# Expert outputs stored by token instead of gathered by token, in a two-layer transformer with experts

**Profiler page.** One profiled execution on the slowest core, in us unless ns is written; L12 is line 12 of the kernel. 1 busy time (PEld: TensorE's weight loads), 2 busy tenths in 40 slices (PEclk: granted clock), 3 DMA queues, 4 the chain that ended last, 5 costly groups with the idle time before them and its releaser, 6 DMA issues. The chain is left out here.

```text
span 2411.9 us, 44702 instructions
## 1 busy us (share of the span) xinstructions
PE 2020.5 (84%) x12912; PEld 1194.9 (50%) x12913; DVE 1528.1 (63%) x3338; ACT 1323.5 (55%) x3127; POOL 579.1 (24%) x624
## 2 busy tenths in 40 slices
PE   4599989989999979999224899999999999995991
PEld 4367666666767656666122333343343334332770
DVE  5588777877778752222354977877777787860332
ACT  1256556555655545656101376777677677774440
POOL 0333343433434311111555003000300210000115
PEclk6799999999999999999656799999999999998995
DMA  8000000000100011111210000000000000001112
GB/s 269 26 18 17 17 26 23 17 18 17 30 19 17 17 45 39 39 38 39 74 36 9 1 1 9 1 2 1 10 1 2 1 10 1 1 1 74 44 44 75
DMA packets 53803, 67.99 MB, mean 28 GB/s; under 512 B 9313, under 2 KB 42977, under 8 KB 52962
## 3 DMA queue, kind: packets, MB, share of 16 engines
q1 hardware_dynamic: 43618, 45.03, 5.9%
q0 software_dynamic: 9984, 20.47, 2.9%
HBM read 41.35 MB, written 24.12 MB: 27 GB/s over the span
## 5 line engine op out<-in xcount | busy, mean ns | idle before, releaser
L1256 DVE TENSOR_REDUCE a_halfmax<-ps 128x2 f32<-128x1024 f32 x512 | 601.6, 1220 | 133.8 <-PE ps L1143 131.9
L1366 ACT ACTIVATE a_probT<-ps 128x512 f32<-128x512 f32 x1024 | 544.7, 601 | 248.1 <-PE ps L1196 247.1
L1196 PE MATMUL ps<-a_qm,a_padded 64*128 64x512 f32 x1024 | 362.5, 446 | 28.5 <-ACT a_padded L1319 17.9
L536 ACT ACTIVATE a_prob<-a_masked,a_negmax 128x256 f32<-128x256 f32 (+1 forms) x512 | 249.2, 488 | 209.0 <-DVE a_negmax L467 209.0
L1196 PEld LDWEIGHTS ps<-a_qm,a_padded 64*128 64x128 f32 x1024 | 160.0, 186 | 328.9 <-ACT a_probT L1366 275.7
L1143 PE MATMUL ps<-a_padded,a_qs 64*128 64x512 f32 x1024 | 284.1, 475 | 44.4 <-DVE a_halfmax L1256 24.5
L357 PE MATMUL ps<-a_xnb,a_w_qk 128*128 128x512 f32 x512 | 257.2, 628 | 36.8 <-DMA a_w_qk<-in_qkv 19.8
L1206 PE MATMUL ps<-a_probT,a_vaug 128*32 128x512 f32 x2048 | 275.0, 609 | 0.7 <-ACT a_probT L1366 0.7
L316 POOL TENSOR_TENSOR a_qk<-a_rope 128x512 f32<-128x512 f32 x128 | 163.3, 1288 | 339.5 <-DVE a_rope L450 338.5
L809 POOL DMA_DIRECT2D rows_out<-e_y x120 | 64.7, 539 | 653.9 <-DVE e_y L894 316.8
L467 DVE CUSTOM_DVE_ANT_0 a_masked<-ps,mask 128x256 f32<-128x256 f32 (+1 forms) x512 | 176.8, 399 | 9.2 <-PE ps L380 9.2
(11 more groups left out here) (186 smaller groups left out, 3229.3 us busy)
## 6 DMA issues: line engine op xcount, KB each, us to landing
a_w_qk<-in_qkv SPq DMA_DIRECT2D x16, 512.0 KB, 3.6
e_xt<-rows_in SPq DMA_DIRECT2D x120, 64.0 KB, 1.8
rows_out<-e_y POOLq DMA_DIRECT2D x120, 64.0 KB, 1.8
rows_in<-n_zeros SPq DMA_DIRECT2D x1, 4864.0 KB, 28.9
up<-in_up SPq DMA_DIRECT2D x2, 2048.0 KB, 14.4
down<-in_down SPq DMA_DIRECT2D x2, 2048.0 KB, 7.4
rows_in<-n_zeros SPq DMA_DIRECT2D x1, 2816.0 KB, 38.6
x<-in_x SPq DMA_DIRECT2D x8, 256.0 KB, 5.6
```

The costliest lines, as they stand in the source:

```text
L536: nc.scalar.activation(prob[:, m % 2, h, keys(m)], masked[:, m % 2, h, keys(m)], ACT.Exp, bias=negmax[:, m % 2, h:h + 1], scale=-1.0, accu ...
L1196: nc.tensor.matmul(line_bank(n), padded[rows, k % G, HEADS[i] % 2, kt * P:(kt + 1) * P], qm[rows, k % 2, qc * CH:(qc + 1) * CH], start=Tru ...
L1256: nc.vector.tensor_reduce(halfmax[:, k % 2, t, pair::2, c], banks, AX.X, ALU.max, negate=True).then_inc(dve_free, 1)
L1366: nc.scalar.activation(probT[:, u % NPB, :], line_bank(n), ACT.Exp, scale=HD1 ** -0.5).then_inc(line_free, 1)
```

**Old kernel.**

| what | value |
| --- | --- |
| time before, median of 3 runs | 2411.04 us (2407.93 to 2412.28) |
| profiled execution, its own time | 2413.67 us |
| span of the profiled execution | 2411.9 us |
| mean granted TensorE clock | 0.923 of full speed |
| busy PE, DVE, ACT, POOL | 2020.5, 1528.1, 1323.5, 579.1 us |
| packets of the software DMA queue (q0) | 9984, 20.47 MB |
| packets of the hardware DMA queue (q1) | 43618, 45.03 MB |

**Computes.**

```python
x = L0_attn_hidden_states
xn = _layernorm(x)
x = x + _L0_attn_ref(xn, ...) + _L0_ffn_ref(xn, ...)
xn = _layernorm(x)
x = x + _L1_attn_ref(xn, ...) + _L1_ffn_ref(xn, ...)

# _L0_ffn_ref: two experts of each token, weights made to sum to 1
for e in range(N_EXPERTS):
    gated = jax.nn.silu(flat @ Wg[e]) * (flat @ Wu[e])
    output = output + combine[:, e:e + 1] * (gated @ Wd[e])

# _L1_ffn_ref: one expert of each token, tokens past the capacity dropped
h = jax.nn.relu(jnp.einsum('ecm,emf->ecf', dispatched, w1) + b1[:, None, :])
expert_out = jnp.einsum('ecf,efm->ecm', h, w2) + b2[:, None, :]
combined = jnp.einsum('sec,ecm->sm', combine, expert_out)
```

**Modification.** Each row of the sorted buffer becomes 130 words: 128 values, the slot of the token in the output (k * 4096 + token) and its weight. The expert loop copies the two extra words of its tile aside as tags, multiplies the result by the weight while it moves it out of PSUM, and GpSimd stores it by an indirect store to its slot, so that the results lie in token order (empty slots of the sorted buffer carry an index out of bounds, and are not stored). The next activation load now waits for the tag copy. The second layer norm and `combine` read the results with plain loads, 256 KB each, and add them with one operation a chunk. The zero fill covers the wider buffers and, new, the results of layer 1, since dropped tokens write nothing. `Scatter` stages the rows with their two words, once for each k.

```diff
@@ layer_norm
+            for i in range(NC if plan else 0):
+                for k in range(top):
+                    sp.dma_start(got[:, k, tiles(i), :], rows[k, :, tiles(i), :]).then_inc(x_ready[i], 16)
             for dst, src in first:
                 sp.dma_start(dst, src).then_inc(first_loaded, 16)
             for dst, src in rest:
                 sp.dma_start(dst, src).then_inc(rest_loaded, 16)
             if zero:
-                sp.wait_ge(zero_ready, 1)
+                sp.wait_ge(zero_ready, 2)
             for dst in zero:
-                sp.dma_start(dst.rearrange("a p d -> p a d"), zeros[:, None, :].to_broadcast([P, dst.shape[0], D])).then_inc(rest_loaded, 16)
+                n, width = dst.shape[0], dst.shape[2]
+                sp.dma_start(dst.rearrange("a p d -> p a d"), zeros[:, None, 0:width].to_broadcast([P, n, width])).then_inc(rest_loaded, 16)
...
-            for t in range(NT if plan else 0):
-                for k in range(top):
-                    nc.gpsimd.indirect_dma_start(
-                        out=got[:, t, k, :], out_offset=None, in_=rows,
-                        in_offset=bass.IndirectOffsetOnAxis(ap=plan["gather"][:, k, t:t + 1], axis=0)).then_inc(x_ready[t // TC], 16)
+                pool.wait_ge(zero_ready, 1)
+                nc.gpsimd.memset(zeros[:, D:D + 1].bitcast(U32), NOWHERE).then_inc(zero_ready, 1)
...
-                dve.wait_ge(x_ready[i], 16 * TC * top if plan else 16)
+                dve.wait_ge(x_ready[i], 16 * max(top, 1))
                 for k in range(top):
                     if k:
-                        dve.wait_ge(added, (i * top + k) * TC)
-                    for t in range(i * TC, (i + 1) * TC):
-                        nc.vector.scalar_tensor_tensor(x[:, t, :], got[:, t, k, :], plan["weight"][:, k, t:t + 1], x[:, t, :],
-                                                       ALU.mult, ALU.add).then_inc(added, 1)
+                        dve.wait_ge(added, i * top + k)
+                    nc.vector.tensor_tensor(x[:, tiles(i), :], got[:, k, tiles(i), :], x[:, tiles(i), :], ALU.add).then_inc(added, 1)
@@ route: the computation of plan["gather"] goes (4 small operations in layer 0, 2 in layer 1)
@@ Scatter.step
         nc.gpsimd.tensor_copy(self.index[:], self.plan["scatter"][:, :, bass.ds(it * n, n)]).then_inc(self.staged, 1)
-        nc.gpsimd.tensor_copy(self.xn[:], self.xn_all[:, bass.ds(it * n, n), :]).then_inc(self.staged, 1)
-        pool.wait_ge(self.staged, ONE + it * 2 + 2)
+        nc.gpsimd.tensor_copy(self.xn[:, :, :, D].bitcast(U32), self.slots[:, 0:top, bass.ds(it * n, n)]).then_inc(self.staged, 1)
+        nc.gpsimd.tensor_copy(self.xn[:, :, :, D + 1], self.plan["weight"][:, :, bass.ds(it * n, n)]).then_inc(self.staged, 1)
+        for k in range(top):
+            nc.gpsimd.tensor_copy(self.xn[:, k, :, 0:D], self.xn_all[:, bass.ds(it * n, n), :]).then_inc(self.staged, 1)
+        pool.wait_ge(self.staged, ONE + (it + 1) * each)
@@ combine
+        @block.sync
+        def _(sp):
+            for c in range(NC):
+                sp.dma_start(got[:, tiles(c), :], rows[:, tiles(c), :]).then_inc(gathered[c], 16)
+            for c in range(NC):
+                sp.wait_ge(added, c + 1)
+                sp.dma_start(out_dram[:, tiles(c), :], x[:, tiles(c), :]).then_inc(stored, 16)
+            sp.wait_ge(stored, 16 * NC)
...
+            for c in range(NC):
+                dve.wait_ge(gathered[c], 16)
+                nc.vector.tensor_tensor(x[:, tiles(c), :], got[:, tiles(c), :], x[:, tiles(c), :], ALU.add).then_inc(added, 1)
@@ experts
-                    sp.wait_ge(x_turned, ONE + s + 1)
+                    sp.wait_ge(tagged, ONE + s + 1)
                     sp.dma_start(xt[:, j, :], rows_in[bass.ds(s, 1), :, :].rearrange("a p d -> p (a d)")).then_inc(x_loaded[j], 16)
...
+            pool.dma_start(y[:, 1, :], ident[:]).then_inc(y_stored[1], 16)
...
                     pool.wait_ge(y_kept, ONE + s + 2)
                     alone(pool)
-                    pool.dma_start(rows_out[bass.ds(s, 1), :, :].rearrange("a p d -> p (a d)"), y[:, j, :]).then_inc(y_stored[j], 16)
-                    pool.wait_ge(y_stored[j], (i * (UNROLL // 2) + at // 2 + 1) * 16)
+                    pool.wait_ge(y_stored[1 - j], (i * (UNROLL // 2) + (at + 1) // 2 + 1 - at % 2) * 16)
                     pool.sem_inc(y_free, 1)
+                    nc.gpsimd.indirect_dma_start(
+                        out=rows_out, out_offset=bass.IndirectOffsetOnAxis(ap=tag[:, j, 0:1], axis=0), in_=y[:, j, :], in_offset=None,
+                        bounds_check=last, oob_is_err=False).then_inc(y_stored[j], 16)
...
+                    dve.wait_ge(y_free, ONE + s)
+                    nc.vector.tensor_copy(tag[:, j, :], tags[:, (at + 1) % UNROLL, :]).then_inc(tag_ready, 1)
+                    dve.wait_ge(x_turned, ONE + s + 3)
+                    nc.vector.tensor_copy(tags[:, at, :], xt[:, j, D:D + 2].bitcast(U32)).then_inc(tagged, 1)
                     dve.wait_ge(y_ready, ONE + s + 1)
-                    dve.wait_ge(y_free, ONE + s)
-                    nc.vector.tensor_copy(y[:, j, :], ps[:, 6 + j, 0:D]).then_inc(y_kept, 1)
+                    dve.wait_ge(tag_ready, ONE + s + 1)
+                    nc.vector.tensor_scalar(y[:, j, :], ps[:, 6 + j, 0:D], tag[:, j, 1:2].bitcast(F32), None, ALU.mult).then_inc(y_kept, 1)
@@ build
-        rows_in = [nc.dram_tensor(f"rows_in{n}", [steps, P, D], F32).ap() for n, steps in enumerate((STEPS0, STEPS1))]
-        rows_out = [nc.dram_tensor(f"rows_out{n}", [steps, P, D], F32).ap() for n, steps in enumerate((STEPS0, STEPS1))]
+        rows_in = [nc.dram_tensor(f"rows_in{n}", [steps, P, RW], F32).ap() for n, steps in enumerate((STEPS0, STEPS1))]
+        rows_out = [nc.dram_tensor(f"rows_out{n}", [top * NT, P, D], F32).ap() for n, top in enumerate((2, 1))]
...
-                   pairs(["cos0", "sin0", "mask"] + weights0), rows_in, values_out=(t["bias0"], t["wo0"]))
+                   pairs(["cos0", "sin0", "mask"] + weights0), rows_in + rows_out[1:], values_out=(t["bias0"], t["wo0"]))
```

More of the change, by code:

```diff
@@ L32 @@
 HI, LO = 24, 25
+RW = D + 2
+NOWHERE = 1 << 20
 ONE = 1
@@ L81, in layer_norm @@
     var, rstd = sb(name + "var", [P, NT]), sb(name + "rstd", [P, NT])
-    zeros = sb(name + "zeros", [P, D])
+    zeros = sb(name + "zeros", [P, RW])
     top = plan["top"] if plan else 0
-    got = sb(name + "got", [P, NT, top, D]) if plan else None
+    got = sb(name + "got", [P, top, NT, D]) if plan else None
     x_ready = [sem(name + f"x_ready{i}") for i in range(NC)]
@@ L124, in measure @@
             def measure(i):
-                dve.wait_ge(x_ready[i], 16 * TC * top if plan else 16)
+                dve.wait_ge(x_ready[i], 16 * max(top, 1))
                 for k in range(top):
                     if k:
-                        dve.wait_ge(added, (i * top + k) * TC)
-                    for t in range(i * TC, (i + 1) * TC):
-                        nc.vector.scalar_tensor_tensor(x[:, t, :], got[:, t, k, :], plan["weight"][:, k, t:t + 1], x[:, t, :],
-                                                       ALU.mult, ALU.add).then_inc(added, 1)
+                        dve.wait_ge(added, i * top + k)
+                    nc.vector.tensor_tensor(x[:, tiles(i), :], got[:, k, tiles(i), :], x[:, tiles(i), :], ALU.add).then_inc(added, 1)
                 if plan:
-                    dve.wait_ge(added, (i + 1) * top * TC)
+                    dve.wait_ge(added, (i + 1) * top)
                 for t in range(i * TC, (i + 1) * TC):
@@ L571, in _, with route @@
             run(act, program)
-def route(nc, name, logits, top, plan, iota, tiles, tri, ones, later, sb, ps, sem):
+def route(nc, name, logits, top, plan, iota, tiles, tri, ones, later, sb, ps, sem, slots=None):
     full = [P, NT, E]
@@ L605, in flat @@
                 return a[:].rearrange("p t e -> p (t e)")
+            if slots:
+                do(nc.vector.tensor_copy(slots[0][:], slots[1][:]))
             do(nc.vector.tensor_reduce(small[:], logits[:], AX.X, ALU.max))
@@ L669, in _ @@
                     do(nc.vector.tensor_copy(plan["scatter"][:, k, :], place[:]))
-                    do(nc.vector.tensor_scalar(place[:], place[:], float(LAG * P), None, ALU.add))
-                    do(nc.vector.tensor_copy(plan["gather"][:, k, :], place[:]))
             else:
@@ L684, in _ @@
                 do(nc.vector.tensor_copy(plan["scatter"][:, 0, :], place[:]))
-                do(nc.vector.tensor_scalar(place[:], place[:], float(E * CAP - 1), float(LAG * P), ALU.min, ALU.add))
-                do(nc.vector.tensor_copy(plan["gather"][:, 0, :], place[:]))
         @block.scalar
@@ L706, with __init__ @@
 class Scatter:
-    def __init__(self, nc, name, xn_all, plan, rows, last, tiles, sb, sem, alone):
+    def __init__(self, nc, name, xn_all, plan, rows, last, tiles, slots, sb, sem, alone):
         top = plan["top"]
```

(83 more changed lines are left out.)

**Estimate beforehand.** GpSimd's gathers were taken to limit the second layer norm and the last stage. Minus 28, minus 22, plus 4 and plus 2 (expert loops), plus 4 (start), minus 1 (routing) gave minus 41: 2370 us, between 2348 and 2398.

**After the run.**

| what | before | after |
| --- | --- | --- |
| median of 4 runs | 2411.66 us (2407.93 to 2413.29) | 2370.28 us (2369.6 to 2372.03) |
| profiled execution, its own time / span | 2413.67 / 2411.9 us | 2369.6 / 2367.8 us |

The account below looks back on a forecast made before the run.

Parts of the forecast that it names:

- the two places of the gain: Second layer norm, minus 28 us, and last stage, minus 22 us, where plain loads replace GpSimd's gathers.
- Five terms of the sum: Second layer norm minus 28 us, last stage minus 22, first expert loop plus 4, second plus 2, start plus 4.
- forecast minus 28 us, with 1 us more for routing: Second layer norm: last chunk ends near 1225 instead of 1253.8 us; routing loses a few small operations, minus 1 us.
- The chunk: Second layer norm: VectorE needs 7 chunks of about 5.2 us, two wide adds replacing eight narrow ones.
- the 20 us for 2 MB of loads and 2 MB of stores: Last stage: loads and stores at the same rates take about 20 us with latency, so minus 22 us.
- 2.2 to 2.5 plus some 0.3: Second expert loop: us per store, each after the previous landed; just under the 3.07 us step, so plus 2 us.
- mostly behind routing: Start: filling 2 MB more with zeros lies mostly behind routing, plus 4 us.
- no slack in such a step, so plus 4 us: First expert loop: activation load waits for VectorE's tag copy, ready at 1107.9 us like the transpose; plus 4 over 76 steps.
- The strongest way to the other side: Indirect stores of 3.6 us pace all 120 steps, half-rate zero fill: about 2456 us; slower had chance 0.06.

**Why the prediction was right, and where its terms were not.**

The main cause of the 41.4 us is that GpSimd no longer issues 96 gathers one after another. Before, it issued one every 1.25 us, which held the second layer norm for 80 us and the last stage for 40. With the gathers replaced by plain loads of as many bytes, and the rest as before, the kernel took 2353.6 us against 2410.4: 56.8 us faster, more than the whole change (that kernel takes the results as they lie and leaves out putting them back in token order). VectorE's narrow multiplications by the weight were still there in that kernel; as wide adds they make the second layer norm only 6.5 us shorter.

The prediction said 2370 us and the median is 2370.3, but this is closer than its terms deserve. The direction, the two places of the gain and the waiting for the bias were right. Five terms of the sum missed by 3 to 8 us each, and that they cancelled is luck:

- **Second layer norm: forecast minus 28 us, with 1 us more for routing; the trace shows minus 34.9 with the attention behind it, 33.2 of them in the layer norm.** The step that said that the router weights and the bias, queued behind 4 MB of results, would hold the first normalisation was right: the trace shows 10.33 us of waiting, and with these small loads issued first the kernel took 2362.1 us, 8.2 us less. The chunk was right too, 5.2 us. The loads were faster than estimated: SyncE issued the 16 within 12 us, and the first normalisation began 17.9 us after the stage's first DMA, where the forecast had 20.4. The last chunk ended 56.0 us after that DMA, where the forecast had 60.4. The stages behind the layer norm gave the other 1.7 us.
- **Last stage: forecast minus 22 us, measured minus 29.9.** The step that failed is the 20 us for 2 MB of loads and 2 MB of stores. They took 15.0 us, latency included, at 280 GB/s. The stores of the first chunks, issued from 2357.8 on, run beside the loads of the last; that this overlap makes the rate is argued, and no run takes it away. The forecast also ended the stage before at the last landing, 42.5 us: it took 44.9, with the last adds and the last store behind the landing.
- **Second expert loop: forecast plus 2 us, measured plus 9.2.** Two readings failed. The step of the loop was taken as 3.07 us, the span of the 44 loads divided by 44. That span holds a wait of 13 us at the start, and from the first to the last store a step took 2.92 us on the mean, so there was less room than assumed. And the stores were taken as "2.2 to 2.5 plus some 0.3": the landing of an indirect store is 2.2 us, but from there to the start of the next one GpSimd needs 3.08 - 2.2 = 0.9 us, not 0.3. The 0.3 is the gap between gathers that wait for nothing; here a wait, the signal to VectorE and the dispatch lie in between. Before, 1.8 us of landing and about 1.0 us behind it (a store at 2281.54, the next at 2284.32, 2.78 us apart) fitted into TensorE's step, 2.86 us as a rule; 3.08 does not. With the store issued ahead of the wait for the one before, so that two are in flight, the stores come every 2.86 us again (2.90 on the mean), the loop takes 153.3 us instead of 161.8, and the kernel 2363.7 us.
- **Start: forecast plus 4 us, measured plus 11.8.** The step that failed is "mostly behind routing". The landing was indeed behind it (the added fill landed at 72.0 us, and routing ran until 88.3), but the issuing was not: one dma_start of 2 MB held SyncE for 15.0 us, the two wider fills for 33.2 instead of 25.7, and the barrier ahead of routing waits for all engines, SyncE too. VectorE stood still for 12.7 us at it. With this one fill issued on the other side of the barrier, the same bytes and the same landing, the kernel took 2357.3 us, 13.0 us less.
- **First expert loop: forecast plus 4 us, measured plus 1.0.** The step that failed is "no slack in such a step, so plus 4 us". The longer load path does show, as a wait of 0.54 us for the load in one step, but the loop hardly lengthens by it: four steps, one pass of the loop body, took 13.5 us before and 13.4 after, from store to store. GpSimd's cycle of 3.08 us stays under the 3.4 us of a step there, and with two stores in flight the loop took 276.7 us against 277.3.
- **Banded attention: forecast 0, measured minus 1.2.** No run explains this one.

The strongest way to the other side was an issue-to-issue time of 3.6 us for the indirect stores, with the zero fill at half its rate. Measured, the stores come every 3.08 us, and while the two fills were being issued the DMA engines moved 283 GB/s instead of 365.

On the landing of such a store, the Trainium skill, page "DMA: Bandwidth & Descriptors", section "Anatomy of one DMA — SWDGE (gpsimd) path", gives a fixed part of about 2.0 us, most of it the receipt of the write, plus the bytes at 436 GB/s. By this the estimate for 64 KB is 2.15 us, and the trace agrees with 2.2 for the indirect store; the direct store of 64 KB that GpSimd issued before landed in 1.8 us, less than the fixed part alone. The same page, section "Issuing engines are not separate DMA queues", says that the sequencer's time to initiate a DMA is usually small beside the DMA itself. That is so for the 256 KB loads, 0.5 to 0.8 us of issue to 5 us of landing, and for the first fill, 0.43 us to 40.4; it is not so for the fills queued behind it, 15.0 us of issue to 25.9 us of landing for the last, and here it decided the stage.

**What to carry to other kernels.**

Look for a stage in which one engine issues many small indirect DMAs while the others wait: their number times the time from one issue to the next is the length of the stage, and turning the indirection round, into a loop with slack, takes it away. Check then the period of the loop that gets it, with the wait at its start taken out, and against it the time from the landing to the next issue as measured in a loop that waits, and not from a run of issues without waits. And count the time for which a large DMA that queues behind another holds the engine that issues it: ahead of a barrier, that is on the path of everybody.

**What the runs showed that was not expected.**

- A fill from SBUF of 2 MB in rows of 512 bytes holds the issuing engine for 13.6 to 15.0 us when it queues behind other large fills, while the 256 KB loads of the second layer norm take 0.4 to 1.3 us each to issue. Size alone doesn't do it: the fill of 4.9 MB, first of the three, was issued in 0.43 us, and the 2.9 MB behind it held SyncE for 32.8 us.
- Widening the fill's rows from 512 to 520 bytes, 1.6% more bytes, raised the issue of the two fills from 25.7 to 33.2 us (34.4 to 34.7 in the three other kernels with these rows) and the landing of the larger one from 28.9 to 40.4 us. The third fill was queued behind it, so the traces don't separate the two reasons for the landing; the issue ended before the third began.
- 4 MB of results in rows of 512 bytes were never late for VectorE at 0.5 MB per 5.2 us, and 4 MB in and out of the last stage moved at 280 GB/s.
